# The order of decays, levels and suffix sums in the scan of a two-layer decoder

**Trace summary.** One profiled execution on the slowest core, in us unless ns is written; L12 is line 12 of the kernel. 1 busy time (PEld: TensorE's weight loads), 2 busy tenths in 40 slices (PEclk: granted clock), 3 DMA queues, 4 the chain that ended last, 5 costly groups with the idle time before them and its releaser, 6 DMA issues.

```text
span 164.2 us, 2969 instructions; the slowest of 8 cores (161.5 to 164.2 us)
## 1 busy us (share of the span) xinstructions
PE 138.8 (85%) x1149; PEld 90.6 (55%) x1149; DVE 85.4 (52%) x275; ACT 67.8 (41%) x127; POOL 36.4 (22%) x55
## 2 busy tenths in 40 slices
PE   0499989899976768889999996998878999999980
PEld 0245454688722324635556543553454899999980
DVE  0064364889499896336674743335964413121134
ACT  3048474522764438432424254411261475323310
POOL 8405044401132111760154251002002000000002
PEclk9999999999999999999999999999999999999997
DMA  4999999930000000000000000000000000000001
GB/s 111 218 297 316 311 336 327 326 144 0 6 0 0 0 0 0 4 0 0 2 2 4 0 4 0 4 0 0 0 0 0 0 4 2 0 0 4 0 0 32
DMA packets 2656, 10.08 MB, mean 61 GB/s; under 512 B 433, under 2 KB 1105, under 8 KB 2258
## 3 DMA queue, kind: packets, MB, share of 16 engines
q1 hardware_dynamic: 2498, 9.62, 18.9%
q10 hardware_dynamic: 144, 0.26, 0.7%
HBM read 9.75 MB, written 0.13 MB: 60 GB/s over the span
## 4 chain that ended last, share of the span: by engine, by line
PE 65%; DVE 17%; ACT 5%; issue 4%; DMA 3%; POOL 3%; POOLq 0%; DVEq 0%; ACTq 0%
PE bank L1355 10%; PE bank L1337 10%; PE bank L1174 7%; PE bank L1187 4%; DMA w_in<-in_w_in 3%; PE bank L935 3%; PE bank L930 3%; PE bank L1148 3%; PE bank L1220 3%; DVE stats L649 2%; PE bank L964 2%; ACT decay_mem L443 2%; DVE x L660 2%; DVE hid_mem L800 2%; ACT hq_mem L443 2%
## 5 line engine op out<-in xcount | busy, mean ns | idle before, releaser
L389 POOL TENSOR_TENSOR rstd<-var,minus_half 128x2 f32<-128x2 f32 (+1 forms) x12 | 7.5, 624 | 79.5 <-DVE var L654 79.3
L832 DVE CUSTOM_DVE_ANT_0 level_mem<-bank,s_pack_sel 128x256 bf16<-128x256 f32 (+1 forms) x32 | 16.5, 555 | 13.7 <-PE bank L1174 13.6
L443 ACT ACTIVATE level_mem<-bank 128x512 f32<-128x512 f32 (+2 forms) x30 | 12.5, 435 | 20.7 <-PE bank L1337 17.0
L930 PE MATMUL bank<-warm 128*128 128x512 bf16 x78 | 19.3, 380 | 0.0
L1355 PEld LDWEIGHTS bank<-experts,level_mem 128*128 128x128 f32 x144 | 18.6, 191 | 1.0 <-ACT level_mem L443 0.2
L1355 PE MATMUL bank<-experts,level_mem 128*128 128x128 f32 x144 | 18.9, 276 | 0.0
L1337 PE MATMUL bank<-x5T,experts 128*128 128x256 f32 x72 | 18.5, 382 | 0.0
L1174 PE MATMUL bank<-chan_mem 32*128 32x256 f32 (+1 forms) x64 | 16.3, 521 | 1.0 <-DVE smax L832 1.0
L913 DVE SCALAR_TENSOR_TENSOR hq_mem<-bank,gates,hq_mem 128x128 f32<-128x128 f32 x16 | 5.6, 351 | 18.4 <-PE bank L1355 18.4
L443 ACT ACTIVATE decay_mem<-bank 128x896 f32<-128x896 f32 (+1 forms) x12 | 9.3, 809 | 13.8 <-PE bank L1187 10.1
L1337 PEld LDWEIGHTS bank<-x5T,experts 128*128 128x128 f32 x72 | 12.4, 191 | 1.5 <-ACT x5T L443 0.5
(11 more groups left out here) (242 smaller groups left out, 249.6 us busy)
## 6 DMA issues: line engine op xcount, KB each, us to landing
experts<-in_w SPq DMA_DIRECT2D x3, 1536.0 KB, 22.0
s_pack_ffn<-in_pack_ffn SPq DMA_DIRECT2D x1, 768.0 KB, 11.8
s_pack_cross<-in_pack_cross SPq DMA_DIRECT2D x1, 748.0 KB, 14.1
s_pack_lev<-in_pack_lev SPq DMA_DIRECT2D x1, 576.0 KB, 8.6
s_pack_mem<-in_pack_mem SPq DMA_DIRECT2D x1, 560.0 KB, 12.6
s_pack_att<-in_pack_att SPq DMA_DIRECT2D x1, 512.5 KB, 15.2
s_pack_out<-in_pack_out SPq DMA_DIRECT2D x1, 448.0 KB, 9.4
s_pack_bc<-in_pack_bc SPq DMA_DIRECT2D x1, 320.0 KB, 6.8
```

The source lines that it names most:

```text
L389: pool.tensor_tensor(rstd[:, k - 1, tt], var[:, k - 1, tt], minus_half[:, tt], ALU.pow).then_inc(rstd_ready[k - 1], 1)
L443: return nc.scalar.activation(out_, in_, func, **kw)
L832: V.tensor_tensor_reduce(out=masked_scores[:, p % 4, 0:keys], in0=place_bank(p)[:, 0:keys], in1=tri_q[:, T - keys:], scale=1.0, scalar=NEG ...
L930: mmul(bank[free][:], warm[:, 0:P], warm[:], start=True, stop=True)
```

**Timings so far.**

- measured, three runs: 165.64, 166.89, 167.39 us; median 166.89
- the profiled execution: 165.98 us
- its span on the slowest core (core 5): 164.2 us
- spans of all cores: 161.5 to 164.2 us
- busy share: TensorE, VectorE, ScalarE, GpSimd: 85%, 52%, 41%, 22%
- chain that ended last: TensorE, VectorE, ScalarE, GpSimd: 65%, 17%, 5%, 3%

**Task.**

```
xz = einsum('bld,ed->ble', x, W_in);  x_in, z = split(xz)
xc = silu(conv1d(x_in) + conv_b)
B, C, dt = W_x(xc);  dt = softplus(dt);  A = -exp(A_log)
h  = exp(A * dt) * h + x_t * (B_t * dt)        # one step for each token
y  = (h * C).sum() + xc * D;  y = y * silu(z);  out = y @ W_out
```

**Modification.** TensorE issues the decays of tile 1 before the second turn of channels, and the decays of tile 2 and the levels of tile 1 before the suffix sums instead of behind them. ScalarE takes the exponential of tile 2 and copies the far blocks of tile 1 before the exponential of the suffix sums; that of tile 3 follows it.

```diff
@@ ScalarE @@
             far_blocks(0)
+            decay(2)
+            far_blocks(1)
             act.wait_ge(gsuf_ready, 1)
             do(esuf[:], bank[4][:, 0:NT * DS].rearrange("p (n s) -> p n s", s=DS), ACT.Exp).then_inc(esuf_ready, 1)
-            decay(2)
             decay(3)
-            far_blocks(1)
             arrived(act, "pack_ffn")
             sum_of(0)
             far_blocks(2)
@@ TensorE @@
             decays(0)
+            decays(1)
             turn_channels(1)
-            decays(1)
             levels(0)
+            decays(2)
+            levels(1)
             pe.wait_ge(btok_ready, 1)
             pe.wait_ge(dta_ready, NT)
             for t in range(NT):
                 last = mmul(bank[4][:, t * DS:(t + 1) * DS], suf[:], dta[:, t, 0:DS], start=True, stop=True)
             last.then_inc(gsuf_ready, 1)
-            decays(2)
-            levels(1)
             pe.wait_ge(b_ready, 1)
             pe.wait_ge(bt_first, 1)
             decays(3)
```

**Effect.** Faster: a run takes 0.76% less time than it did.

| | before | with the change |
|---|---|---|
| median | 166.72 us | 165.27 us |
| ratio, 95% interval | | 0.9924 (0.9902 to 0.9946) |
| profiled execution | 165.98 us | 166.37 us |
| its span on the slowest core | 164.2 us (core 5) | 164.6 us (core 0) |
| spans of its other cores | 161.5 to 164.1 us | 160.7 to 162.0 us |

The medians are of all 22 runs of each kernel, and the ratio leaves out the slow ones, four of the 22 with the change (one of 191.56 us). 0.76% of 166.72 us is 1.27 us less, between 0.90 and 1.63 us. The profiled execution with the change is one of its longer ones: core 0 alone took 164.6 us. The page shows why to look at other cores, too.

The account below looks back on a forecast made before the run. TensorE was taken to set the pace between 20 and 36 us, except for two waits. Their gains, 0.55 + 0.56 = 1.1 us, taken from 166.9 gave 165.8 us, range 164.7 to 166.9.

Parts of the forecast that it names:

- The first wait: TensorE's 0.79 us ahead of the first levels, for tile 1's exponentials; shrinks, levels of tile 0 about 0.55 us earlier.
- The second wait: TensorE's 0.56 us ahead of the first carry, for GpSimd's product; goes too, carry at about 28.1 against 29.22.
- The slide of the suffix exponential: On ScalarE, from 25.05 to about 26.6 us, the price; ends near 27.0, GpSimd's suffix product ready at 27.7.
- The step that failed: TensorE from the carry to 36 us: almost no pause, so the 1.1 us gain passes whole to the end.
- The rival, slower by crowding on GpSimd and VectorE: Suffix exponential holds GpSimd's suffix product and carry; GpSimd and VectorE slow each other: 167.9 us; slower by over 1% 0.06.

**Why the prediction was right in its total and wrong in one of its steps.**

The forecast was 165.8 us (164.7 to 166.9), 0.7% less; measured was 165.27 us, ratio 0.9924 (0.9902 to 0.9946).

**The main cause, as forecast: TensorE bounds the scan stage, and the new order shortens one of its waits and takes out another.** Counted from VectorE's first scaled decay, the first levels (the scan's products within tile 0) start at 3.4 instead of 3.9 us and the first carry (the product that starts the state between tiles) at 9.0 instead of 10.3 us. Each part works alone: with only the decays of tile 1 moved, the next layer's first product came 0.57 us earlier and the kernel took 0.9942 of its time (0.9907 to 0.9976); with only the other part, 1.01 us earlier on the one core without a pause, and 0.9942 (0.9918 to 0.9967). What follows the stage takes 124.2 us in every trace, so what is won by the end of the stage passes whole to the end of the kernel.

**The first wait: 0.55 us forecast, 0.48 us measured.** The forecast moved the exponential of tile 1 ahead, and it comes when it should. But the first levels also wait for VectorE's product of tile 0, which ends at 3.20 us in either order and now ends last, so they cannot start much before 3.4 us. TensorE still idles for 0.46 us of the 0.79 us.

**The second wait: right, and a little undersized.** The carry was laid 1.1 us earlier and came 1.28 us earlier. The slide of the suffix exponential (1.4 us) costs nothing since GpSimd is busy with its 1.78 us product until then, as argued. ScalarE's part of the change is needed: with TensorE's new order and ScalarE's old one the carry came at 11.0 us, and the kernel was slower, ratio 1.0060 (1.0034 to 1.0085).

**The step that failed: "from the carry to 36 us TensorE works almost without a pause, so the gain should pass whole".** It was wrong in two ways, of opposite sign. A third term, the granted clock, the forecast did not have.

- More was there to win. From the carry to the next layer's first product the kernel before takes 10.76 us (21.03 - 10.27), and the new order, where no pause falls in, 10.39 us (19.38 - 8.99). Most of these 0.37 us is a wait of the second outputs for the first state, which VectorE made late: its masked copy of tile 1 waited 0.90 us for the far blocks, and then took 1.42 us beside GpSimd's product of tile 3. The kernel before, core 5, the chain first, then TensorE's weight load, VectorE and GpSimd:

```profile
31.54 0.49 PE bank L1012 x2
```
```profile
31.54 0.30 PEld L1012 LDWEIGHTS bank<-level_mem,token_mem 128*128 128x128 f32 x2 [0.40 <-DVE hst L712]
29.14 1.42 DVE L729 COPY_PREDICATED level_mem<-s_pack_lmask,level_mem 128x128 f32<-128x128 int16 x1 [0.90 <-ACT level_mem L443]
30.47 0.68 DVE L706 TENSOR_TENSOR hid_mem<-decay_mem,token_mem 128x512 f32<-128x512 f32 x1
31.07 0.41 DVE L712 COPY hst<-bank 128x256 f32<-128x256 f32 x1
29.13 1.27 POOL L404 TENSOR_TENSOR decay_mem<-decay_mem,token_mem 128x512 f32<-128x512 f32 x1
```

  With the change the same copy waits for nothing and takes 0.41 us, no longer beside that product, and those first products of the outputs take 0.22 us on the chain in place of 0.49:

```profile
24.73 0.41 DVE L729 COPY_PREDICATED level_mem<-s_pack_lmask,level_mem 128x128 f32<-128x128 int16 x1
```

- A new cost took much of it back: a pause of TensorE of 0.17 to 1.25 us by core in the levels of tile 2, absent before. **The 4.7 MB of expert loads cause it, and what fits all of its traces is that TensorE's own instruction stream arrives late behind them.** Holding those loads back until the first norm removed it from all cores, brought the next layer's first product to 19.4 us on every core (21.0 before, 19.7 to 20.3 with the change alone on seven of eight), and took the kernel to 0.9855 of its time (0.9830 to 0.9881). The same hold in the kernel before changed nothing, 1.0008 (0.9976 to 1.0041). The packet of instructions started at 4.4 to 5.1 us with the loads held, at 7.7 to 9.1 us without, and on no core of any trace did TensorE start the instruction at the pause less than 2.17 us behind it.

- The clock fell on fewer cores. In the timed runs that the ratios rest on, the mean granted clock of a core is either 0.992 or more, or 0.990 or less, and in the traces the cores at 0.990 or less are those whose clock fell in this stage. That was so for 57 of 192 cores of the kernel before, and for the slowest core in 19 of its 24 runs; with the change for 4 of 144, with the loads held as well for 0 of 48. In the trace of the kernel before such a fall cost one core 0.98 us.

So the new order frees 1.65 us in this stage and gives back 0.35 to 0.89 us on the seven cores that kept their clock: the pause and about 0.2 us around it. In the median core of the profiled execution 0.87 us are left (21.03 - 20.16), just under the timed 0.90 to 1.63 us. The rest of the timed 1.27 us fits the rarer falls of the clock, and so does the time with the loads held, 2.44 us less than before (166.91 - 164.47) where the stage is 1.65 us shorter. By an estimate from the spans, the median slowest core went from 165.1 to 163.5 us, and the slowest core at full clock from 164.0 to 163.2. Why the new order makes the falls rarer is not shown. The forecast of 1.1 us met the total by luck: it lacked a further gain, a new cost and the clock, and they nearly cancel.

The Trainium skill, "Runtime: NRT & Kernel Launch", section "Instruction fetch mechanics", says that each sequencer fetches its own instructions in blocks of 16 KiB over a DMA queue, mostly hidden. The trace agrees on the block (queue q8 has 9 packets of instructions, 0.15 MB in all) but not that it is hidden here: 0.17 to 1.25 us were paid on each of eight cores.

**The rival, slower by crowding on GpSimd and VectorE, did not come.** GpSimd's products of tiles 2 and 3 take 1.78 and 1.77 us beside VectorE's multiplications, against 1.78 and 1.27 us before, but nothing waits for the last of them. The crowding that cost something was in the kernel before: the copy of 1.42 us above, which the new order takes away from GpSimd's product.

**What to carry to other kernels.**

When a stage is bound by one engine, find each of its waits, follow each back through the engines that feed it, and move both ends of the hand-off: a producer's result issued early gains nothing while the consumer's stream asks for something else first (ratio 1.0060 here, against 0.9924 with both moved). After closing gaps look for new pauses whose releaser is "issue": an engine that runs faster can reach instructions that have not arrived, above all while bulk loads fill the queues, and loads that nothing needs yet can start later (here they had landed some 90 us before their first use, and holding them was worth 0.7% once the order was tight, nothing before). Compare such a stage core by core, from an instruction of its own, since starts that differ by 2.7 us and single clock dips hide a microsecond in the span of the slowest core.

**What was not expected of the hardware.**

- **Bulk loads delayed an instruction packet by some 3.6 us**: with the queues moving 346 GB/s it started 7.7 to 9.1 us after the first scaled decay (8.25 in the mean), with the loads held at 4.4 to 5.1 us (4.67 in the mean), for the same TensorE code. TensorE went on 2.2 to 2.8 us after the packet's start on all eight cores.
- **The granted clock fell on single cores while TensorE was busy nearly throughout.** Each fall came behind a wait. In stretches of 2 us the rows of core 0 with the change show 0.73, 0.50 and 0.92, and it lost about 1.5 us behind a wait of 1.25 us. One core of the kernel before lost 0.98 us behind a wait of 0.8 us, and four of eight cores with ScalarE's old order 1.6 us each behind one of 1.9 us. Seven other cores with the wait of 0.8 us and four with that of 1.9 us kept the full clock.
- **How often it fell goes with the order of the work and not with the loads.** By the mean clock of the cores in the timed runs it fell on 57 of 192 with the order before, on 6 of 80 with the decays of tile 1 moved alone, on 4 of 64 with the other part alone, on 4 of 144 with both, and on 56 of 96 with TensorE's new order and ScalarE's old one. With the loads held in the order before it still fell on 32 of 96, against 42 of 136 without the hold on the same chip, and in that trace with empty DMA queues. Why one core falls and its neighbour does not stays open.
- The Trainium skill, "TensorE: Matmul & The Clock Gate", says in its part 1 that an idle TensorE drops to 1.2 GHz. The trace agrees in part: the falls lie behind waits of 0.8 to 1.9 us, but they begin when TensorE is busy again, and seven of eight cores with a wait of 0.8 us show none.
